# Two attentions on eight cores: maxima copied per head pair, columns weighed in halves, causal keys masked by products

## The edit

- `topped` copies the maxima's row for each two heads (7 copies on ScalarE, the last on VectorE) instead of at five uneven steps, four of them on ScalarE; the last unit pair has another bank.
- `weigh` handles half of the keys for all four heads, and the halves are spread between the steps of scores; the last column is no longer weighed head by head.
- Layer 0's causal keys are masked in the key scores by products (`key_mask`); the clamping and its tile are gone.
- Rounding takes 10 steps on VectorE and none on GpSimd; for the weight, 8 of the 10 run before the attention, among the first loads.
- v0 and its bias are loaded after k0 and q0 have landed; `wsel` is built on GpSimd, not loaded.
- Fillers are fewer in most places, and ScalarE's copies of w1 and w2 are placed elsewhere.

```diff
-TOPS_BEFORE = (1, 2, 3, 3, 4, 4, 5, 5)
-TOP_STEP = (1, 2, 4, 6, 7)
-WARM = {"load": 14, "x": 5, "cst": 5, "ctx": 3, "norm0": 3, "k0": 2, "keys": 3, "queries": 4, "first": (3, 8), "step": (3, 2), "fill": (4, 3),
-        "last": (4, 3), "on": (4, 4), "onT": 3, "left": 3, "k1": 4, "k1_rows": 2, "chain": 3, "ffn": 4, "sum": 5, "stats": 4, "root": 5, "norm": 4,
-        "qproj": 4, "x3": 2}
+WARM = {"load": 14, "x": 2, "cst": 2, "ctx": 2, "norm0": 1, "k0": 3, "keys": 1, "queries": 2, "first": (0, 8), "step": (2, 2),
+        "on": (4, 4), "onT": 3, "left": 3, "k1": 4, "k1_rows": 2, "chain": 4, "chain2": 4, "ffn": 4, "sum": 5, "stats": 4, "root": 5, "norm": 4,
+        "qproj": 3, "x3": 2}
...
-        TOP = bank(7, S, 2 * S)
+        TOP = (bank(7, S, 2 * S),) * 3 + (bank(4, S, 2 * S),)
...
+            def key_mask(m):
+
+                pe.matmul(bank(key_bank(m))[:, 192:192 + SEG], causal_b[:], eye_b[:, 0:SEG], start=False, stop=True,
+                          skip_group_check=True).then_inc(s["kscores0_ps"], 1)
...
+                if l == 0:
+                    for m in keys:
+                        key_mask(m)
...
-            def weigh(l, t, kt, heads=range(4)):
-
+            def weigh(l, t, kt):
+
+
+                if kt == 0:
+                    pe.wait_ge(s[f"exp{l}_sb"], 4 * t + 4)
+
+                if t < 2:
+                    pe.wait_ge(s[f"top{l}_sb"], (4, 5, 6, 6)[2 * t + kt])
...
                 scores(l, 3, 0)
                 keep_warm_inside(l, warm, 4)
                 tops(l, 2)
                 scores(l, 4, 1)
+                keep_warm_inside(l, warm, 5)
                 tops(l, 3)
-                keep_warm_inside(l, fill, 5)
                 scores(l, 5, 2)
-                keep_warm_inside(l, warm, 6)
+                pe.wait_ge(s[f"v{l}_sb"], 2)
+                weigh(l, 0, 0)
+                tops(l, 4)
                 scores(l, 6, 3)
-                pe.wait_ge(s[f"v{l}_sb"], 2)
-                weigh_column(l, 0)
-                tops(l, 4)
-                keep_warm_inside(l, warm, 7)
+                weigh(l, 0, 1)
                 tops(l, 5)
-                keep_warm_inside(l, fill, 7)
                 scores(l, 7, 4)
-                weigh_column(l, 1)
                 tops(l, 6)
+                weigh(l, 1, 0)
                 scores(l, None, 5)
-                keep_warm_inside(l, fill, 8)
+                weigh(l, 1, 1)
+                tops(l, 7)
                 scores(l, None, 6)
-                tops(l, 7)
-                keep_warm_inside(l, WARM["last"][l], 8)
+                weigh(l, 2, 0)
                 scores(l, None, 7)
-                weigh_column(l, 2)
+                weigh(l, 2, 1)
                 turn_weighted(l, 0)
-                weighed_ready(l, 3, 1)
-                for kt in range(2):
-                    weigh(l, NT - 1, kt, (0, 1))
-                for i in (2, 3):
-                    keep_warm(2, 5)
-                    weighed_ready(l, 3, i)
-                    for kt in range(2):
-                        last = weigh(l, NT - 1, kt, (i,))
-                last.then_inc(s[f"weighed{l}_ps"], 1)
+
                 pe.wait_ge(s["late_in"], 16)
                 for qt in range(2):
+                    pe.wait_ge(s[f"exp{l}_sb"], 14 + qt)
                     pe.matmul(Y[qt], ones[:], bias_row("bo", l), start=True, stop=False)
-                keep_warm(WARM["on"][l])
+                weigh(l, 3, 0)
+                weigh(l, 3, 1)
+                keep_warm(WARM["on"][l], 5)
                 turn_weighted(l, 1)
...
-            pe.wait_ge(s["xd_step"], 20)
+
+            pe.wait_ge(s["xd_step"], 10)
             keep_warm(WARM["chain"])
+            pe.wait_ge(s["xd_step"], 14)
+            keep_warm(WARM["chain2"])
...
-                t, rows_of = ((0, slice(0, 64)), (0, slice(64, 128)), (1, slice(0, 128)), (2, slice(0, 128)), (3, slice(0, 64)))[n]
-                act.wait_ge(s[f"top{l}_ps"], TOP_STEP[n])
-                act.activation(qs[l][rows_of, t], TOP[rows_of], ACT.Copy, scale=-1.0).then_inc(s[f"top{l}_sb"], 1)
+                t, rows_of = n // 2, slice(64 * (n % 2), 64 * (n % 2) + 64)
+                act.wait_ge(s[f"top{l}_ps"], n + 1)
+                act.activation(qs[l][rows_of, t], TOP[t][rows_of], ACT.Copy, scale=-1.0).then_inc(s[f"top{l}_sb"], 1)
...
+                for n in range(2, 6):
+                    exponentials(l, range(2 * n - 4, 2 * n - 2))
+                    topped(l, n)
                 if l == 0:
-                    exponentials(l, range(0, 3))
-                    topped(l, 2)
-                    exponentials(l, range(3, 4))
+                    exponentials(l, range(8, 10))
+                    topped(l, 6)
+                    exponentials(l, range(10, 11))
                     w1_high((0,))
...
+                else:
+                    exponentials(l, range(8, 9))
+                    topped(l, 6)
+                    exponentials(l, range(9, H))
+                    split_high(w2h, w2raw, 3, "w2_in", "w2h_sb")
...
+            w1_high((3,))
             copy(ks[1][:, 0:2], B[:, 0:2, 0:S], "kst1_ps", 1, "kst1_act")
             copy(ks[1][:, 2:4], B[:, 6:8, 0:S], "kst1_ps", 2, "kst1_act")
-            w1_high((4, 5))
-            for k in range(2):
-                split_high(w2h, w2raw, k, "w2_in", "w2h_sb")
+            w1_high((4,))
             for qt in range(2):
                 copy(half(xdT, qt), XDT[qt], "xdT_ps", qt + 1, "xdT_sb")
...
-            w1_high((6, 7))
-            for k in range(2, 4):
+            w1_high((5, 6, 7))
+            for k in range(2):
                 split_high(w2h, w2raw, k, "w2_in", "w2h_sb")
...
-            def hide(t, heads):
...
+                power = eb[:, v].bitcast(F32)
+                n = step(dve.scalar_tensor_tensor(yq[:, v], power, -2.0 ** -23, yq[:, v], ALU.mult, ALU.add))
                 yield
                 dve.wait_ge(s[steps], n)
-                n = step(dve.tensor_tensor(yq[:, v], yq[:, v], ib[:, v].bitcast(F32), ALU.mult))
+                n = step(dve.scalar_tensor_tensor(rq[:, v], power, 1572864.0, yq[:, v], ALU.mult, ALU.add))
                 yield
                 dve.wait_ge(s[steps], n)
-                n = step(dve.tensor_scalar(rq[:, v], yq[:, v], 12582912.0, -12582912.0, ALU.add, ALU.add))
+                n = step(dve.scalar_tensor_tensor(rq[:, v], power, -1572864.0, rq[:, v], ALU.mult, ALU.add))
                 yield
```

More of the change, by code:

```diff
@@ L152, in program @@
         onT = sb("onT", [128, S])
[L154 to L157, removed]
+        scales_w, scales_x = ([sb(f"{n}_{of}", [128, w * NB]) for n in ("bmax", "scl", "rscl")] for of, w in (("w", 1), ("x", 2)))
+        rounding_w = [sb(n, [128, NB, 32], dt) for n, dt in (("w_q", F32), ("w_r", F32), ("w_e", I32))]
+        rounding_x = [P[:, 0, n // 2, n % 2 * 256:n % 2 * 256 + 256].bitcast(F32 if n < 2 else I32).rearrange("p (n k) -> p n k", k=32)
+                      for n in range(3)]
         xd = sb("xd", [128, 2 * NB, 32])
@@ L252, in _ @@
             sp.wait_ge(s["q0_in"], 16)
-            for name, dst, src in (("w1_in", w1raw[:], w1), ("o0_in", wqo[0][:, 512:], qo0[:, 512:])):
+            for name, dst, src in (("v0_in", wkv[0][:, 512:], kv0[:, 512:]), ("v0_in", bv_row[:], late_in[:, 0:128]),
+                                   ("w1_in", w1raw[:], w1), ("o0_in", wqo[0][:, 512:], qo0[:, 512:])):
                 sp.dma_start(dst, src).then_inc(s[name], 16)
@@ L326, in key_scores @@
                 last = pe.matmul(bank(key_bank(m))[:, b:e], ks[l][r, t, kt * 128:kt * 128 + 128], qs[l][r, t, a:z],
-                                 start=kt == 0, stop=True, skip_group_check=True)
-                if kt == 1:
-                    last.then_inc(s[f"kscores{l}_ps"], 1)
+                                 start=kt == 0, stop=l == 1, skip_group_check=True)
+                if kt == 1 and l == 1:
+                    last.then_inc(s["kscores1_ps"], 1)
+            def key_mask(m):
+                pe.matmul(bank(key_bank(m))[:, 192:192 + SEG], causal_b[:], eye_b[:, 0:SEG], start=False, stop=True,
+                          skip_group_check=True).then_inc(s["kscores0_ps"], 1)
             def key_bank_free(l, m):
@@ L355, in scores @@
                 elif keys:
-                    pe.wait_ge(s[f"top{l}_sb"], TOPS_BEFORE[key_unit])
+                    pe.wait_ge(s[f"top{l}_sb"], key_unit + 1)
                 for n in range(2):
@@ L375, in tops @@
                 pe.wait_ge(s[f"max{l}"], n + 1)
+                if n >= 1 and n != 6:
+                    pe.wait_ge(s[f"top{l}_sb"], n)
                 if p == 0:
[L377 to L382, removed]
+                    pe.matmul(TOP[t], neg_eye[:], qs[l][:, t], start=n != 4, stop=False, skip_group_check=True)
                 for qt in range(2):
-                    last = pe.matmul(half(TOP, qt), mxs[:, p, qt], neg_eye[:], start=False, stop=True, skip_group_check=True)
```

(157 more changed lines are left out.)

32 lines of the change are left out of this document (4 added, 28 removed).

## What the kernel has to compute

```python
x = x + tanh(g_xattn[0]) * attn0(layernorm(x), ctx)        # 16 heads of 8, trinity mask
x = x + tanh(g_ffn[0])   * ffn0(layernorm(x))
x = x + tanh(g_xattn[1]) * attn1(layernorm(x), ctx, side, mask)
x = x + tanh(g_ffn[1])   * moe(layernorm(x))
# attention: softmax(q @ k.T * scale + mask) @ v @ Wo + bo
# trinity mask: three image segments of 64 attend within themselves;
# text rows attend to all image tokens and causally to text tokens
# ffn0: scales = max(|block of 32|) / 7.5; q = nearest_on_fp6_grid(block / scales)
#       out = (xq * xs) @ (wq * ws).T + bias
# moe: h = relu(x @ W1[e] + b1[e]); o = h @ W2[e] + b2[e]; sum of the top two, layernorm
```

## The kernel as it stood

| | before |
|---|---|
| median of 3 runs | 115.9 us (115.27 to 115.99) |
| profiled execution, its own time | 115.11 us |
| its span on core 5, the slowest | 113.3 us (cores 111.6 to 113.3) |
| TensorE busy | 102.7 us, 91% |
| VectorE busy | 69.6 us, 61% |
| ScalarE busy | 59.3 us, 52% |
| GpSimd busy | 44.3 us, 39% |
| fillers, line 274 and line 282 | 27.8 and 9.4 us |
| chain that ended last | PE 67%, DVE 15%, DMA 6%, ACT 5% |
| granted TensorE clock, mean of a core | 0.977 to 1.000 |

### One profiled run, no edit

How to read it: one execution, slowest core, us unless ns; L and a number is a source line. 1 busy time by engine, 2 the same in 40 slices (tenths; PEclk the granted TensorE clock), 3 DMA queues, 4 the chain that set the end, 5 groups by cost and what they waited for, 6 DMA issues and landing times.

```text
span 113.3 us, 2327 instructions; the slowest of 8 cores (111.6 to 113.3 us)
## 1 busy us (share of the span) xinstructions
PE 102.7 (91%) x848; PEld 83.5 (74%) x848; DVE 69.6 (61%) x202; ACT 59.3 (52%) x141; POOL 44.3 (39%) x70
## 2 busy tenths in 40 slices
PE   5999999979999967998999989999998999999960
PEld 5978787767668857777666653477787999999840
DVE  0724589973803993518984532024389779999962
ACT  2325536947411689932684682011267787776810
POOL 8795013840000227399999910000425043311300
PEclk9999999999999999999999995999999999999997
DMA  3856989997100000000000000000000000000001
GB/s 90 139 166 191 220 320 222 328 292 278 75 0 23 6 0 0 0 3 0 0 0 6 0 0 6 0 0 0 0 0 0 3 6 0 0 0 0 9 0 46
DMA packets 2504, 6.87 MB, mean 61 GB/s; under 512 B 423, under 2 KB 1576, under 8 KB 2236
## 3 DMA queue, kind: packets, MB, share of 16 engines
q1 hardware_dynamic: 2052, 6.26, 19.9%
q10 hardware_dynamic: 440, 0.46, 1.7%
HBM read 6.59 MB, written 0.13 MB: 59 GB/s over the span
## 4 chain that ended last, share of the span: by engine, by line
PE 67%; DVE 15%; DMA 6%; ACT 5%; issue 4%; ACTq 1%; DVEq 0%
PE B L391 9%; PE B L274 8%; PE B L516 8%; DMA wkv<-in_kv 6%; PE B L562 4%; PE B L315 4%; PE B L563 3%; PE B L564 3%; PE B L326 3%; PE B L300 3%; PE B L282 2%; DVE mxs L952 2%; PE B L384 2%; DVE mxs L950 2%; DVE mxs L949 1%
## 5 line engine op out<-in xcount | busy, mean ns | idle before, releaser
L274 PE MATMUL B<-zeros 128*128 128x256 f32 x146 | 27.8, 322 | 2.6 <-DVE P L1053 1.3
L274 PEld LDWEIGHTS B<-zeros 128*128 128x128 f32 x146 | 21.9, 212 | 5.5 <-DVE P L1053 1.5
L791 ACT ACTIVATE P<-B 128x320 f32<-128x320 f32 (+1 forms) x32 | 15.2, 517 | 3.8 <-PE B L326 3.5
L831 ACT ACTIVATE P<-B,late 128x256 f32<-128x256 f32 x32 | 12.6, 479 | 4.1 <-PE B L516 4.0
L1101 DVE TENSOR_TENSOR stacks_sb<-P,stacks_sb 128x512 fp32r<-128x512 f32 x16 | 12.3, 771 | 0.5
L391 PE MATMUL B<-P,vst 128*32 128x256 f32 (+2 forms) x128 | 12.2, 383 | 0.0
L952 DVE TENSOR_REDUCE mxs<-B 128x4 fp32r<-128x1024 f32 x8 | 9.7, 1225 | 2.6 <-PE B L384 1.5
L1216 POOL TENSOR_TENSOR w1l<-w1raw,w1h 128x1024 fp32r<-128x1024 f32 x4 | 9.4, 2366 | 1.9 <-DVE xd L1057 1.9
L562 PE MATMUL B<-stacks_sb,w2h 128*128 128x256 f32 x32 | 9.5, 296 | 0.7 <-DVE stacks_sb L1101 0.7
L282 PE MATMUL B<-zeros 128*128 128x256 f32 x48 | 9.4, 305 | 0.6 <-DVE mxs L950 0.6
L1216 POOL TENSOR_TENSOR w2l<-w2raw,w2h 128x1024 fp32r<-128x1024 f32 x4 | 9.4, 2363 | 0.0
(11 more groups left out here) (242 smaller groups left out, 218.5 us busy)
## 6 DMA issues: line engine op xcount, KB each, us to landing
w1raw<-in_w SPq DMA_DIRECT2D x1, 2048.0 KB, 10.2
w2raw<-in_w SPq DMA_DIRECT2D x1, 2048.0 KB, 18.8
late<-in_late SPq DMA_DIRECT2D x1, 472.0 KB, 12.9
wkv<-in_kv SPq DMA_DIRECT2D x1, 320.0 KB, 10.4
wqo<-in_qo SPq DMA_DIRECT2D x1, 320.0 KB, 11.4
wqo<-in_qo SPq DMA_DIRECT2D x1, 256.0 KB, 6.4
wkv<-in_kv ACTq DMA_DIRECT2D x1, 256.0 KB, 6.5
xin<-in_x SPq DMA_DIRECT2D x1, 128.0 KB, 2.6
```

The costliest lines, as they stand in the source:

```text
L274: pe.matmul(bank(dst, half_of * S, half_of * S + S), zeros[:, 0:128], zeros[:], start=half_of == 0, stop=True, skip_group_check=True)
L791: act.activation(P[:, t % 2, i, 0:n], bank(key_bank(m), 0, n), ACT.Exp, scale=SCALE).then_inc(s[f"exp{l}_sb"], 1)
L831: act.activation(hr[:, e % 2, f], src, ACT.Relu, bias=c("b1")[:, k:k + 1]).then_inc(s["relu_sb"], 1)
```

## A guess before measuring

Both attentions were taken as limited by order and TensorE more than bytes. Gains in loops, last columns, between layers and front summed to 9.5 us, booked as 7.5, giving 108.4 us, range 104.8 to 112.8.

## On the chip

Change in run time: +1.7%.

The changed kernel took 116.65 us (median of 6 runs, 116.16 to 117.69), the kernel before 115.27 us beside it (median of 6, 113.9 to 115.99): a ratio of 1.0169, 95% interval 1.0089 to 1.025. It is slower, by 1.7%, and the time lies above the forecast range. In many of the executions one die's cores show a lower clock than the other's; here that is the very effect under study, so single cores are compared by their own clock, and two of the experiments have no ratio.

The account below looks back on a forecast made before the run.

Parts of the forecast that it names:

- the strongest way to the other side: With fewer fillers TensorE's clock falls to 1.2 GHz over most of layer 1's attention: 118 us; chance of slower 0.06.
- the front: Ahead of the attentions, fewer fillers and less loaded ahead of the query weights gain 0.5 us.
- The last column weighed whole: At each attention's end, weighing the last column whole, not by heads, gains 2.2 us in layer 0, 2.8 in layer 1.
- The loops: Attention loops gain 1.5 us each: layer 0 by masking with products, layer 1 by copying maxima per head pair.
- Between the layers: Between the layers, w2 copies moved behind xdT's on ScalarE and fewer rounding steps gain 1 us.
- The total: Over the whole kernel, gains sum to 9.5 us, booked as 7.5 us because much will meet other waits.

## Review

### Why the prediction was wrong

- **Main cause.** The changed kernel is slower because it dropped fillers, and TensorE then fell to 1.2 GHz for 17 to 27 us in an attention. The time is that of the slowest of eight cores: of 48 core executions 4 kept the clock and ended at 99.4 to 101.3 us, while 16 had a mean clock under 0.84 and ended at 113.5 to 115.9 us, and every execution had one of those. With all fillers put back and 13 more ahead of layer 0's loop, the same new order of work took 109.72 us against 115.17 us before, no core under 0.99. All dropped fillers put back without the 13 more were not enough: they held the clock on 27 of 32 core executions, but every execution had a core that fell, and the kernel took 120.24 us. It had 199 fillers then, where the kernel before has 194, so the new order ahead of layer 0's loop may have a part in those last falls; that is not shown. These two kernels ran on different chips, on which the kernel before took 115.23 (all fillers back) and 115.17 us (13 more). With the old order of work and its fillers cut to the changed kernel's counts the time rose from 115.23 to 119.88 us. The size agrees within the profile as well: from its first scores to the end of layer 0's attention the slowest core took 26 us where the core at full clock took 17, and 24 us where it took 18 in layer 1; the 15 us, less a start some 2 us earlier (14.3 against 12.0 us), are close to the 13.1 us between their spans.
- **The step that failed.** The sum counted removed fillers as time gained or neutral and left the granted clock where it was before. The loss of the clock stood in the text only as the strongest way to the other side, 118 us by twenty microseconds at half speed, and was given 0.06. The mechanism was right and its chance far too small. That its 118 us lies near the measured 116.65 us is in part luck: it put 20 us at half clock, all in layer 1, on top of a kernel of 108.4 us. Measured were 24 us in layer 0 and 17 us in layer 1 on the slowest core, which ended 13.1 us after a core at full clock with 101.3 us. The profile before had a warning: five of its eight cores dipped to 0.50 for 3.4 us in spite of 194 fillers, and the diff took away 59 of them.
- **Fewer fillers as a gain.** The forecast took 0.5 us for the front, with fewer fillers and less loaded early. It was about 0.9 us on six cores, whose first scores came at 11.6 to 12.5 us instead of 12.4 to 13.3; the other two came to them at 14.0 and 14.3 us, after slower products up to about 11 us. The larger saving is inside the attentions: cores at full clock ended at 99.4 to 101.3 us in the changed kernel, at 100.0 to 101.9 us with the front's 16 fillers put back, and at 104.6 to 106.8 us with the inner fillers put back, 48 more than it has. None of these three kept the clock: they took 116.65, 119.72 and 119.47 us.
- **The last column weighed whole.** 2.2 us forecast for layer 0 and 2.8 us for layer 1. The column took 0.68 us instead of 2.85, and 1.00 instead of 3.8 us, as forecast.
- **The loops.** 1.5 us each forecast, with the products that mask the causal keys paid. The whole attentions got 4.9 and 4.7 us shorter on the core at full clock, against 3.7 and 4.3 us forecast for loop and tail together.
- **Between the layers.** 1 us forecast for moving the w2 copies and the shorter rounding; it was 1.8 us.
- **The total.** 9.5 us summed; 10.7 us (112.0 to 101.3) measured on the core at full clock. It was cut to 7.5 us for waits that would be met, among them seven copies of maxima on ScalarE instead of four; the trace before has five in each attention, and at full clock no such loss shows in the total.
- **Read with the Trainium skill.** The Trainium skill, page "TensorE: Matmul & The Clock Gate", Part 1, says of the clock that "the default state is throttled, and activity releases the throttle", and its table has two states, 1.2 and 2.4 GHz. The traces agree on the two rates: whole windows show 1.00 or 0.50, and those between are windows in which it changed. They do not bear out the release where activity is read as busy time: the slowest core was busy for 8.00 of 8.00 us in windows that stayed at 0.50. The Trainium skill's page "Trainium Kernel Development and Optimization", Performance Expectations, calls matmul busy time a bad metric for how close a kernel is to roofline, because matmuls are pipelined. Here it misled too: TensorE's busy share rose from 91% to 93% in the kernel that was slower.

### What to carry to other kernels

A filler cost about 0.11 us here (13 of them took the full-clock cores from 105.4 to 106.7 us to 107.0 to 108.0), a clock lost for 31 us 12 to 13 us. So before fillers are taken out, or real work is packed tighter where they stood, look at the granted clock of every core in short windows; a dip of 3.4 us on five of eight cores was the warning here. Putting back the same number of fillers was not enough here, with the order of work around them changed: it gave 120.24 us, and 13 more gave 109.72. Judge a change of order at equal clock first (here 10.7 us better on one core), and settle the fillers after, each stage with its own. With eight cores the slowest one counts: a fall that met five of 32 core executions decided all four runs, so a median core, or one good run, says nothing.

### What the runs showed of the hardware that was not expected

- A fall can last as long as the stage does. With the inner fillers in place the clock was held on every core that entered the loop with it, but not brought back: cores that fell at 12 to 14 us stayed at 0.50 for 31 us, to the end of layer 0's attention, and came back among whole-width products and fillers behind it. Being busy did not bring it back: such a core shows 8.00 of 8.00 us busy in every window at 0.50.
- The same program on eight cores fell on some and not on others, and on others again in the next execution: with all fillers put back, core 3, then 4, then 2, then 1 and 4. What picks the core isn't shown. Before the falls in layer 0 the cores that were looked at ran the narrow products over 32 rows that spread keys and queries, with fillers between; which of them counts how much was not measured.
- The kernel before is not safe either: 4 of its 112 core executions in these two sets had a clock of 0.92 and ended at 118.2 to 118.8 us, and so 3 of 14 runs took 120.0 to 120.6 us.
